# Projections as steps of both 16-head attentions' plans in shared blocks, and more dummy matmuls at each attention's end and in the norm

### Which function is being tuned?

```python
def _L0_attn_ref(x, Wq, Wk, Wv, Wo, bo):
    q = split_heads(x @ Wq)
    k = split_heads(x @ Wk)
    v = split_heads(x @ Wv)
    scores = jnp.einsum('bhqd,bhkd->bhqk', q, k)
    scores = jnp.where(causal, scores, -jnp.inf)
    attn = jax.nn.softmax(scores / np.sqrt(HD).astype(np.float32), axis=-1)
    ctx = jnp.einsum('bhqk,bhkd->bhqd', attn, v)
    return ctx @ Wo + bo

# in _L0_ffn_ref, hs = layernorm(x + attention)
Q = (hs @ q_w + q_b).reshape(B, S, H, HD).transpose(0, 2, 1, 3)
K = (hs @ k_w + k_b).reshape(B, S, H, KPH).transpose(0, 2, 1, 3)
V = (hs @ v_w + v_b).reshape(B, S, H, KPH).transpose(0, 2, 1, 3)
scores = jnp.einsum('bhsk,bhtk->bhst', Q[..., :KPH], K) / math.sqrt(KPH)
attn = jax.nn.softmax(scores, axis=-1)

x = _layernorm(x + _L0_attn_ref(...))
x = _layernorm(x + _L0_ffn_ref(...))   # then mixture of experts, a third attention, a second mixture
```

### What was edited?

The transposes and projections ("X") become steps of the attention's plan, and the load, the first attention's block and the norm, the second attention's block are each one block now. The banks of the projections are two or three that the scores or maxima use later. Clearing of `qp` and `kc` goes from VectorE to GpSimd, the load's copies are split over VectorE and ScalarE, the first attention's values are copied by ScalarE, and ScalarE pads all keys of the first group. Dummy matmuls: 2 and 3 more at each attention's last spread and pack, 12 for 8 in the norm; others in the head are moved.

```diff
-    def vector(self, dve):
-        dve.memset(K.maskq[:], 0.0).then_inc(self.s_clear, 1)
-        dve.memset(hb.mz[:].bitcast(F32), 0.0)
-        dve.memset(hb.rr[:].bitcast(F32), 0.0)
-        for i in range(2):
-            dve.memset(hb.kc[i][MROW:, :].bitcast(F32), 0.0)
-        dve.memset(hb.qp[MROW:, :, :].bitcast(F32), 0.0)
-
-        for n in range(NB):
-            dve.wait_ge(self.s_t, n + 1)
-            dve.tensor_copy(hb.XT[:, BANK * n:BANK * n + BANK], K.bank(6 + n)).then_inc(self.s_xt, 1)
...
+        @block.gpsimd
+        def _(pool):
+            pool.dma_start(hb.pick[:], t["pick"]).then_inc(self.s_pick, 16)
+            for dst, name in ((K.identr, "ident"), (hb.sel, "sel")):
+                pool.dma_start(dst[:], t[name]).then_inc(self.s_round, 16)
+            pool.memset(hb.qp[MROW:, :, :].bitcast(F32), 0.0).then_inc(self.s_qz, 1)
+            pool.wait_ge(self.s_m, 16)
+            pool.wait_ge(self.s_clear, 1)
+            pool.wait_ge(self.s_qz, 1)
+            pool.tensor_copy(K.maskq[:, BANK - P:], mask).then_inc(self.s_mask, 1)
+            pool.wait_ge(self.s_mask, 1)
+            pool.memset(hb.v[:], 0.0).then_inc(self.s_zero, 1)
...
+        @block.scalar
+        def _(act):
+            act.wait_ge(self.s_clear, 1)
+            act.activation(K.table[:, 0:1], K.maskq[:, 0:1], ACT.Exp)
+            act.wait_ge(self.s_t, 2)
+            act.activation(hb.XT[:, BANK // 2:BANK], K.bank(7)[:, 0:BANK // 2], ACT.Copy).then_inc(self.s_xt, 1)
+            act.wait_ge(self.s_w, 32)
+
+        @block.vector
+        def _(dve):
+            dve.memset(K.maskq[:], 0.0).then_inc(self.s_clear, 1)
+            dve.memset(hb.mz[:].bitcast(F32), 0.0)
+            dve.memset(hb.rr[:].bitcast(F32), 0.0)
+            dve.wait_ge(self.s_t, 1)
+            dve.tensor_copy(hb.XT[:, 0:BANK // 2], K.bank(6)[:, 0:BANK // 2]).then_inc(self.s_xt, 1)
+            dve.wait_ge(self.s_w, 32)
...
+LOAD_WARM = 10, 2
...
+    def tensor(self, pe, n):
+        (kind, a, cols), hb = self.units[n], self.hb
+        if kind == 3:
+            return self.load.transposes(pe, 1)
+        w, weights = self.banks.claim(pe, self.places[n]), hb.hw[self.layer]
+        self.wait_tokens(pe, kind, a // BANK)
...
     def _(act):
         for s in steps:
             kind, n, i = s
-            if kind == "keys" and not n and (not i or not first):
+            if kind == "project" and n >= proj.ahead:
+                proj.scalar(act, n)
+            if kind == "keys" and not n:
+                if load and not i:
+                    act.wait_ge(load.s_small, load.constants)
...
-            if kind == "keys" and not n and i and first:
-                w, at = banks.filled(dve, work[s]), keys_no[n, i]
-                for j in range(HG):
-                    dve.tensor_scalar(kpad[:, n, j, BANK * i:BANK * i + BANK], w, hb.rows[:, j:j + 1],
-                                      hb.onerow[:, j:j + 1], ALU.mult, ALU.add).then_inc(s_kd[at], 1)
+            if kind == "project" and n >= proj.ahead:
+                proj.vector(dve, n)
...
+            if s in work and not work[s][1]:
+                proj.leave(pe, work[s][0])
+            if kind == "project" and n >= proj.ahead:
+                proj.tensor(pe, n)
+            if kind in ("keys", "queries") and not n:
+                if load and not i:
+                    pe.wait_ge(load.s_mask, 1)
+                    K.fill(pe, HEAD_WARM[kind == "queries"], banks.claim(pe, work[s]))
+                    pe.wait_ge(load.s_pick, 16)
+                proj.done(pe, int(kind == "queries"), i)
...
                 if n + i == 0:
-                    K.keep_warm(pe, 14 if first else 5)
-                elif n == 0 and not first:
+                    if load:
+                        K.fill(pe, HEAD_WARM[2], w)
+                    pe.wait_ge(load.s_qz if load else s_qz, 1)
+                    K.keep_warm(pe, 0 if load else 5)
+                elif n == 0 and not load:
                     K.keep_warm(pe, 1)
...
                 if at >= TILES:
                     pe.wait_ge(s_p, at - TILES + 1)
+                else:
+                    proj.leave(pe, WORK + at)
...
             if kind == "spread":
 
                 w = banks.claim(pe, work[s])
+                if n == last:
+                    K.fill(pe, 2, w)
...
                 w, g, qw = banks.claim(pe, work[s]), jobs[n].g, jobs[n].qw
+                if n == last:
+                    K.fill(pe, 3, w)
...
-            self.round(act, 0)
+            self.proj.scalar(act, 0)
+            K.load_table(act, ACT.Exp, 1)
             transposed(NB - 1)
...
-CONTEXT_WARM = 8
+CONTEXT_WARM = 12
...
+FIRST_UNITS = [(1, 0, BANK), (0, 0, BANK), (3, BANK, BANK), (0, BANK, BANK), (1, BANK, BANK), (2, 0, BANK), (2, BANK, BANK)]
+HEAD_WARM = 1, 3, 3
+SECOND_UNITS = [(0, 0, BANK), (2, 0, BANK), (0, BANK, BANK), (1, 0, OWN), (2, BANK, BANK)]
...
 CAUSAL_PLAN = (
-    "QKKMMMMMMQMMMMMMMMMMT "
-    "MMMMMMSKSSMMSMMSMMSSMMSKSSMMWMMMMMWMMSMWMT "
+    "XXQKXMMMMXMMMXKMMQMMMMMMXMT "
+    "MMXMMMKSSSMMMSMMSMMSSMMSKSSMMWMMMMMWMMSMWMT "
...
 OWN_PLAN = (
-    "QKMMMMMMKMMMKMMMMMMMMMMT "
-    "MSSMSMMSMSKMSWWWSMMSKMMSMSSMSMWWWSMMT "
+    "XXXXKXQMMMMMMMKMMMMMKMMMMMMT "
+    "MMSSMSMMSMSKMSWWWSMMSKMMSMSSMSMWWWSMMT "
```

More of the change, by code:

```diff
@@ L88, with __init__ @@
 class Banks:
-    def __init__(self, ph, tensors):
-        self.full = [ph.sem(f"bank{i}_full") for i in range(len(tensors))]
-        self.free = [ph.sem(f"bank{i}_free") for i in range(len(tensors))]
+    def __init__(self, ph, tensors, name="bank"):
+        self.full = [ph.sem(f"{name}{i}_full") for i in range(len(tensors))]
+        self.free = [ph.sem(f"{name}{i}_free") for i in range(len(tensors))]
         self.tensors = tensors
@@ L177, in __init__ @@
         self.hb = [sb(f"hb{i}", [P, 2]) for i in range(2)]
-        self.vb = [sb(f"vb{i}", [P, D]) for i in range(2)]
+        self.vb = sb("vb", [P, D])
         self.bo = sb("bo", [P, D])
@@ L255, in tensor @@
[L255 to L295, removed]
@@ new lines, in __init__, with part, _ @@
+    def __init__(self, nc, K, hb, t):
+        self.nc, self.K, self.hb, self.t = nc, K, hb, t
+    def part(self):
+        K, hb, t = self.K, self.hb, self.t
+        ph = Phase(self.nc, "load")
+        mask = hb.ctc[:, 0:P]
+        self.s_id, self.s_w, self.s_m, self.s_pick, self.s_round, self.s_zero, self.s_clear, self.s_small = (ph.sem(x) for x in (
+            "identity", "weights", "mask", "pick", "rounded_constants", "zeros", "mask_cleared", "constants"))
+        self.s_x = [ph.sem(f"x{n}") for n in range(NB)]
+        self.s_t, self.s_xt, self.s_mask, self.s_ones, self.s_qz, self.s_kz = (ph.sem(x) for x in (
+            "transposed", "transposes_out", "mask_made", "values_cleared", "queries_cleared", "keys_cleared"))
+        small = [(hb.onerow[:], t["onerow"]), (hb.rows[:], t["rows"]), (hb.sums[:], t["sums"]), (hb.pack[:], t["pack"])]
+        self.constants = 16 * len(small)
+        block = yield ph
+        @block.sync
+        def _(sp):
+            xv = t["x"].rearrange("(c p) d -> p c d", p=P)
+            sp.dma_start(hb.X[:, 0:CB, :], xv[:, 0:CB, :]).then_inc(self.s_x[0], 16)
+            sp.dma_start(K.ident[:], t["ident"]).then_inc(self.s_id, 16)
+            for dst, src in [(hb.hw[0][:], t["hw0"]), (hb.hb[0][:], t["hb0"])]:
+                sp.dma_start(dst, src).then_inc(self.s_w, 16)
+            sp.dma_start(hb.X[:, CB:, :], xv[:, CB:, :]).then_inc(self.s_x[1], 16)
+            sp.dma_start(mask, t["mask"]).then_inc(self.s_m, 16)
+            for dst, src in small:
+                sp.dma_start(dst, src).then_inc(self.s_small, 16)
+        @block.gpsimd
[10 more added lines that the diff above has]
+            pool.memset(hb.v[:], 0.0).then_inc(self.s_zero, 1)
+            pool.wait_ge(self.s_zero, 1)
+            pool.memset(hb.v[:].rearrange("p c g (j r) -> p (c g j) r", r=32)[:, :, ONE:ONE + 1], 1.0).then_inc(self.s_ones, 1)
+            pool.wait_ge(self.s_ones, 1)
+            for i, kc in enumerate(hb.kc):
+                pool.memset(kc[MROW:, :].bitcast(F32), 0.0).then_inc(self.s_kz, 1)
+                pool.wait_ge(self.s_kz, i + 1)
+        @block.scalar
[13 more added lines that the diff above has]
+            dve.wait_ge(self.s_w, 32)
+        @block.tensor
+        def _(pe):
+            pe.wait_ge(self.s_clear, 1)
+            K.keep_warm(pe, LOAD_WARM[0], BANK - P)
+            pe.wait_ge(self.s_id, 16)
+            self.transposes(pe, 0)
+            K.keep_warm(pe, LOAD_WARM[1], BANK - P, 3)
+            pe.wait_ge(self.s_w, 32)
@@ new lines, in transposes, with second_half @@
+    def transposes(self, pe, n):
+        pe.wait_ge(self.s_x[n], 16)
+        if n:
+            pe.wait_ge(self.s_xt, 2)
+        for c in range(CB):
+            last = pe.transpose(self.K.bank(6 + c // 2)[:, P * (c % 2):P * (c % 2) + P], self.hb.X[:, CB * n + c, :], self.K.ident[:])
+            if c % 2:
```

(115 more changed lines are left out.)

64 lines of the change are left out of this document (14 added, 50 removed).

### What did one profiled run look like?

One profiled execution on the slowest core, in us unless ns is written; L12 is line 12 of the kernel. 1 busy time (PEld: TensorE's weight loads), 2 busy tenths in 40 slices (PEclk: granted clock), 3 DMA queues, 4 the chain that ended last, 5 costly groups with the idle time before them and its releaser, 6 DMA issues. The chain is left out here.

```text
span 400.1 us, 7629 instructions; the slowest of 8 cores (396.6 to 400.1 us)
## 1 busy us (share of the span) xinstructions
PE 363.0 (91%) x2623; PEld 242.0 (60%) x2623; DVE 262.4 (66%) x730; ACT 224.9 (56%) x446; POOL 117.3 (29%) x182
## 2 busy tenths in 40 slices
PE   4889999999999997878999997797999999998992
PEld 2554565656565664463577664675476776575992
DVE  7489999988777711367997701654569885435434
ACT  1233285878697883365477884547175644307453
POOL 6003461812112343406650002305002856300000
PEclk9798999999999999599999999999899999998997
DMA  6060221000000000004207100993535000000000
GB/s 139 1 158 2 58 59 16 11 1 4 8 10 4 9 8 11 0 0 101 49 2 184 38 5 13 312 278 82 138 101 107 2 1 2 2 2 0 2 1 13
DMA packets 25718, 19.33 MB, mean 48 GB/s; under 512 B 11600, under 2 KB 23088, under 8 KB 25552
## 3 DMA queue, kind: packets, MB, share of 16 engines
q1 hardware_dynamic: 25248, 18.45, 18.5%
q0 software_dynamic: 432, 0.39, 0.4%
HBM read 11.09 MB, written 1.18 MB: 31 GB/s over the span
## 5 line engine op out<-in xcount | busy, mean ns | idle before, releaser
L597 ACT ACTIVATE attn_pr<-psum 128x512 f32<-128x512 f32 (+1 forms) x216 | 110.0, 593 | 39.5 <-PE psum L735 38.7
L658 DVE TENSOR_REDUCE attn_mx<-psum 128x1 f32<-128x512 f32 x128 | 79.0, 685 | 10.1 <-PE psum L723 9.5
L723 PE MATMUL psum<-kpad,qp 128*128 128x512 f32 (+3 forms) x256 | 82.5, 391 | 2.1 <-DVE mz L654 0.8
L735 PE MATMUL psum<-qp,kpad 128*128 128x256 f32 (+3 forms) x320 | 78.4, 334 | 0.1
L735 PEld LDWEIGHTS psum<-qp,kpad 128*128 128x128 f32 x320 | 51.7, 189 | 23.4 <-ACT attn_pr L597 12.2
L654 DVE CUSTOM_DVE_ANT_0 psum<-psum,maskq_sb 128x128 f32<-128x128 f32 (+3 forms) x128 | 58.5, 532 | 9.6 <-PE psum L723 9.1
L723 PEld LDWEIGHTS psum<-kpad,qp 128*128 128x128 f32 x256 | 45.3, 192 | 19.3 <-issue 5.1
L748 PE MATMUL psum<-attn_pr,v 128*32 128x256 f32 (+3 forms) x640 | 54.5, 449 | 0.0
L554 POOL TENSOR_SCALAR kpad<-kc,rows_sb,onerow_sb 128x512 fp32r<-128x512 f32 x48 | 36.3, 780 | 50.5 <-PE psum L703 35.8
L561 POOL TENSOR_SCALAR_AFFINE_SELECT attn_pr<-attn_pr 128x512 f32<-128x512 f32 x32 | 20.3, 637 | 69.0 <-ACT attn_pr L597 69.0
L1475 ACT ACTIVATE attn_p<-psum 128x512 f32<-128x512 f32 (+3 forms) x48 | 22.5, 490 | 24.0 <-PE psum L1593 23.4
(11 more groups left out here) (205 smaller groups left out, 546.8 us busy)
## 6 DMA issues: line engine op xcount, KB each, us to landing
ex_w<-in_w SPq DMA_DIRECT2D x44, 128.0 KB, 3.4
kc<-khi SPq DMA_DIRECT2D x12, 128.0 KB, 2.4
attn_qa<-attn_qa SPq DMA_DIRECT2D x4, 256.0 KB, 3.3
attn_kb<-attn_ka SPq DMA_DIRECT2D x2, 512.0 KB, 5.0
attn_values<-attn_vs SPq DMA_DIRECT2D x2, 512.0 KB
ex_w<-attn_values SPq DMA_DIRECT2D x2, 512.0 KB, 4.8
kc<-klo SPq DMA_DIRECT2D x6, 128.0 KB, 2.3
qp<-qhi SPq DMA_DIRECT2D x6, 128.0 KB, 2.4
```

Source lines behind the costliest of these rows:

```text
L597: act.activation(pr[chunk_no[n, c] % RING][:, j:j + heads, a:a + w], tiles[at % TILES][:, 0:heads * w].rearrange("p (j q) -> p j q", q=w), ...
L658: last_read = dve.reduce_max(dst, w[:, 0:heads * keys].rearrange("p (j k) -> p j k", j=heads), AX.X, negate=True)
L723: last = pe.matmul(w[:, keys * h:keys * h + keys], qp[:, job.g, q:q + P], kpad[:, job.g, j + h, BANK * x:BANK * x + keys], start=True, sto ...
L735: last = pe.matmul(tiles[at % TILES][:, job.at(c, h)], kpad[:, job.g, j + h, P * c:P * c + P], qp[:, job.g, job.q0 + a:job.q0 + job.qw], s ...
```

### How fast was the old version?

| | |
|---|---|
| median of 3 runs | 402.19 us (401.8 to 402.31) |
| profiled execution | 401.93 us, span of the slowest core 400.1 us |
| spans of the 8 cores | 396.6 to 400.1 us |
| granted clock, mean by core | 0.959 to 0.988 |
| TensorE matmul busy | 363.0 us (91%) |
| VectorE busy | 262.4 us (66%) |
| ScalarE busy | 224.9 us (56%) |
| GpSimd busy | 117.3 us (29%) |

### What was predicted before the run?

TensorE was taken as starved in the opening and full in the attention: 402.2 - 9.7 - 0.9 - 1.0 = 390.6, with a little lost to shared-bank waits 391 us, 8 times in 10 between 387.5 and 395.5.

### Did it help?

New time over old: 0.9915, so faster.

The changed kernel took 399.62 us (median of 5 runs, 398.49 to 400.05) against 402.19 us before; the ratio of the runs is 0.9915, with a 95% interval of 0.989 to 0.994. So it is faster, by 3.4 us by the ratio (0.0085 x 402.19) and 2.6 us by the medians, and not by the 11 us that were forecast. In the profiled executions the spans of the eight cores average 395.2 us after and 398.4 us before.

A forecast was written before the change was run, and what follows sets the result against it.

The forecast's parts named there:

- the opening: Start of the kernel to the first row of maxima: its end moves from 33.40 to about 23.7 us, gaining 9.7 us.
- That the projections follow as soon as VectorE is free: Opening: GpSimd clears, VectorE is free at about 5.2 us, and a 0.4 us half copy precedes the projections.
- The chain from projection to first maximum: Opening: projections 1.7, rounding and splits 1.4 to 2.2, picks 0.9, query copy 0.6, padding 2.76, score 0.7 us; maximum at 13.6.
- Two splits on VectorE between the maxima: First attention's first maxima: two more VectorE splits of 0.75 us each fall between them, giving back part of the lead.
- That the lead is carried to the attention's end: First attention: TensorE full, VectorE nearly full, same work, so the 9.7 us lead is not lost in slack.
- 0.9 us for a pack that is kept warm: First attention's end: pack matmuls took 1.89 us at the low clock; kept warm they take half, 0.9 us less.
- About 1 us won between the attentions: Norm to second attention: first maximum starts as long after the norm; second half's keys stop holding up maxima, about 1 us.
- The rest of the kernel: Second attention's end and beyond: dummy matmuls sit in waits and count as nothing; no further gain was counted.
- The way to the other side: Scores wait for shared banks and ScalarE delays first exponentials, eating the lead: 403.5 us; chance of slower 0.03.

### Why was the prediction wrong?

The forecast was 391 us, 9.7 us of the gain in the opening, 0.9 at the first attention's end and 1.0 between the attentions. The main cause of the miss: the opening gave 4.0 us and not 9.7, because the first projection had to wait for the first weights and their bias, which landed 3 us later than the forecast had them needed. With three loads of constants issued from GpSimd behind its clearing of the queries' padding rows, and no longer ahead of the weights, the first maximum came at 15.38 us instead of 18.05; with 7 dummy matmuls in the rest of the wait it was 14.87, and the kernel took 397.6 us instead of 399.62. Term by term (times are means of the eight cores unless a core is named):

- **That the projections follow as soon as VectorE is free, at 5.6 us: this step failed.** The first transposes ended on time, but the first projection started at 8.6 us: TensorE waited up to 3.8 us for the weights' bias. VectorE's clearing had held the opening before, until 10.2 us, and another limit stood close behind it: in the kernel before, the bias was issued at 2.86 us and landed at about 7.1. The change also moved that limit back: it issued a 256 KB load of constants from GpSimd at 1.31 us that had been issued at 4.55, and two of 64 KB behind it, ahead of and between the 256 KB of weights and their bias. The diff shows that, and the forecast counted no landing time for any load. With these loads put back behind the clearing the first projection started at 7.15 us, so about 1.4 of the 3.0 us are the order of the loads, and the other 1.6 were still there with the old order. The Trainium skill's page "DMA: Bandwidth & Descriptors", section "Latency and other measured facts", puts HBM access latency at 0.2 us on average and 2 us at high load. The traces agree with it in direction only: the same 1 KB bias took 6.5 us from issue to landing on core 1 with the constants ahead of it and 4.3 with them behind, both more than such an access, and no run tells how much of either is the memory's.
- **The chain from projection to first maximum was counted as 8.0 us and took 9.5.** Its sum took the low end of its own terms (they give 8.1 to 8.9), and it priced two projections "cold" at 1.7 us. Cold, at the lower clock of 1.2 GHz, they take 3.4 to 3.8 us (3.75 on core 1 of the kernel before); 1.98 us is their time at 2.4 GHz. The wait for the weights let TensorE's clock fall on six of eight cores (granted clock 0.57 of 2.4 GHz in 9 to 15 us on core 1, 1.00 on cores 2 and 6). With the wait filled by dummy matmuls the same chain took 8.2 us (8.0 to 8.5 over the cores), so the clock cost 1.3 us, and the sum of 8.0 is that of a warm chain.
- **Two splits on VectorE between the maxima, counted with all else there as 1.6 us given back: the size was off.** From the first maximum to the first masked one of the second job (the same heads, the second half of the queries) it is 16.9 us before and 19.6 after, so 2.7 us. On core 1 the splits are 1.5 us, and VectorE waits another 0.80 us while ScalarE pads the second half's keys and so holds a bank that the next scores need; a wait of this kind stands on every core. Core 1 waits 0.61 us more while TensorE makes the first values at a low clock, core 5 less, the others not at all. No run took these waits away; that they are the rest is read from the trace alone.
- **That the lead is carried to the attention's end: right.** It is 3.96 us at the second job and 3.96 us at the last sums.
- **0.9 us for a pack that is kept warm (the two matmuls that gather the last job's context): this step failed.** The added matmuls at the attentions' ends are not in the program, as the name in their condition is bound to something else. The price was also read from one core: in the kernel before, the pack takes 1.89 us on four cores and 1.02 on the other four. With the condition mended the stretch was 0.6 us shorter, and the norm behind it gave nearly all of that back (0.56 us): its projection and its own dummy matmuls then ended too early, and TensorE stood for 3.44 us and ran on at a low clock on three cores.
- **About 1 us won between the attentions: wrong in sign.** The way from the norm's first table load to the first maximum grew by 0.65 us; the load of the exponential's table ahead of the last transposes' copy costs 0.77 us, as moving it showed. The maxima then run 0.37 us faster: the wait in their middle, which ends when ScalarE has padded the second half's keys, is 0.81 us instead of 1.19 on core 1, where the forecast had it vanish. Together that is 0.3 us lost, and not 1.0 won. The Trainium skill's page "ScalarE: Activation LUTs", section "What ACT_TABLE_LOAD costs", has about 1.28 us for the load itself and 2.66 us with the drain. The trace agrees with the 1.28 us and not with the 2.66: ScalarE's next instruction starts 0.02 us behind the load. The cost on this path was 0.77, as 0.5 us of the load stood in a wait for TensorE's transposes.
- **The rest of the kernel was counted as unchanged; it lost 0.4 us by the change.** Ahead of the transposes of the second attention's first maxima TensorE stands for 1.46 us where it was 0.49, and cores 1 and 5 lost 1.4 to 1.5 us to a low clock behind it (granted clock 0.61 in 191 to 194 us on core 1). These two had the longest spans. That the wait starts the fall is read from the traces; no run filled it.

The opening falls short by 3.0 for the weights, 1.5 for the chain (1.3 of it the clock) and 1.1 for the waits among the maxima, which is 5.6 of the 5.7 us missing there. The pack lacks 1.0, the stretch between the attentions 1.3 and the second attention 0.4. With the 5.7 that is 8.4 us, the distance from the forecast gain of 11.6 to the 3.2 us by which the mean span fell. The way to the other side that was named, ScalarE delaying the first exponentials, did not come about: they start 4.2 us earlier than before.

### What carries over to other kernels?

When the thing that holds an opening is taken away, look for what stands next behind it: for each input the first steps need, issue time plus landing time from the trace, and which loads the change puts ahead of it. Size dummy matmuls to the wait they fill, at the clock they will run at, and size them again after every change: 18 were too many in a shortened wait, and 12 too few in a norm that had become warm. Look for waits that a new order of steps opens elsewhere: 1.46 us in the second attention cost the two slowest cores more than the norm's table load did. And count the added instructions in the trace before giving them a price; these ten were not there.

### What did the runs show of the hardware?

- A 1 KB load is not fast because it is small: in the opening it took 6.5 us from issue to landing on core 1 with three loads of constants (384 KB) issued ahead of it, 4.3 with them issued behind it. Over all cores and kernels it was 5.4 to 7.2 against 3.6 to 5.0.
- Where the first projection waited 1.64 us (core 2) or 2.42 us (core 6) the matmuls behind it ran warm, four passes in about 2.0 us; on the six other cores the wait was 2.31 to 3.78 us and they took 3.4 to 3.8 us. The two ranges meet: core 5, at 2.31, began warm and went on cold. The last wait is not all that counts: on core 2 of the kernel with the added dummy matmuls it was 1.03 us, but 2.13 us of idle time stood ahead of the transposes, and the projections took 3.58 us.
- The same wait of 1.44 to 1.46 us in the second attention was followed by a stretch at a low clock on 18 of 56 cores, on one to five cores of each kernel, with the same code and the same length of wait.
- The stores of an earlier job's context at the first attention's end took 4.2 us in the changed kernel on core 1 and 5.5 us on core 4 with GpSimd's loads later, from the same code, and 5.5 us on core 0 of a kernel whose opening was not touched. On a core that meets it, the wait behind it is 1.0 to 1.6 us longer than the usual 2.3; its cause is open.
